# First block's loads split over two queues, one bank and one copy for the last keys' products, first scores moved among the last key products

## The chip, the cores and the metric

The kernel runs on one core of a Trainium2 chip. The metric is the time of one execution in device microseconds; several executions are timed and their median is given. The core has a matrix engine (TensorE; PE in the profile, its weight loads PEld), three elementwise engines (VectorE, DVE; ScalarE, ACT; GpSimd, POOL), a queue processor that issues transfers (SyncE, SP), and 16 transfer (DMA) engines shared by all queues. Engines run their own instruction lists in order and meet through semaphores.

## The reference, cut to what matters

Eight residual steps on x, (2, 512, 128), fp32, with a context of 154 keys of 96 features for each of the two batch entries b:

```
x = x + tanh(g_xattn[0]) * xattn0(layernorm(x), ctx, Wq, Wk, Wv, Wo, bo)    # 16 heads of 64
x = x + tanh(g_ffn[0])   * ffn0(layernorm(x), weight, bias)                 # 8-bit matmul
x = x + tanh(g_xattn[1]) * xattn1(...)                                      # 16 heads of 64, key mask
x = x + tanh(g_ffn[1])   * ffn1(...)                                        # gated mixture of attention heads
...                                                                         # two more pairs
```

The kernel folds the projections of the first two attentions into the keys. For each head h and batch entry it makes G = Wq_h (K_h)^T, so that scores are layernorm(x) G, and VO = V_h Wo_h, so that the output is the sum over heads of P_h VO_h, with P_h the softmax. With 154 keys, VO is stored as the first 128 keys (VOM) and the last 26 keys, padded to 32 (VOR; four heads share the 128 partitions).

## The kernel before, in words

**Key stage** (`pe_pre16`, `act_pre16`, `dve_pre16`, lines 272 to 441). A block n is two heads; blocks 0 to 7 belong to the first attention, 8 to 15 to the second. A pair p is the blocks 2p and 2p+1. On TensorE a pair runs `vo_main(p-1)`, `g(2p)`, `kv(2p+1)`, `vo_rest(p-1)`, `g(2p+1)`, `kv(2p+2)`:

- `kv(n)`: K and V of the block for both batch entries, into banks 0 and 1 (L281, L282; 320 columns, that is 2 x 160 with the padding). ScalarE copies K out (`kt`, L346), VectorE copies V out (`vt`, L421).
- `g(n)`: the two heads' G into banks 2 and 3 (L302). Each head uses 64 of the array's 128 rows. ScalarE copies them out in two copies (`g`, L353).
- `vo_main(p)`: 16 instructions on 64 rows each, into banks 4 and 6 (L314). VectorE copies them out in two copies (`vom`, L427).
- `vo_rest(p)`: 16 instructions on 64 rows and 32 columns, for the last keys; head h of the pair's four goes to partitions 32h to 32h+31 of bank 5 (even h) or bank 7 (odd h) (L324). ScalarE copies them out in four copies of 32 partitions (`vor`, L360). `vo_rest(p)` waits for `vor(p-1)`.

In front of it TensorE runs 13 matmuls on a tile of zeros (`WARM`, L287), and two more after `kv(0)` (`WARM2`, L290). Between the pairs VectorE does parcels of set-up (`dve_setup`, L378: mask, biases, 8-bit weights) and, in the last pairs, the layernorm of the first tile of x (`prepare`: `dve_a_stats`, then GpSimd's `pool_a`, then `dve_a_apply`).

**Loads.** SP issues first ctx with the first half of Wk and Wv (`load96(0, ...)`, L1771), then halves of WqT and Wo of the first attention, and so on; ScalarE issues the rows of biases and gates, the fp32 constants and the mask (L1820 to L1822). `kv(0)` waits for `in_96[0]`, `g(0)` for `in_w0[0]` (L294).

**Attention of the first two layers** (`attention`, L775). A unit u is four heads of one tile of 128 rows of x; step i runs `pe_scores(u=i)`, `dve_max(u=i)`, `act_exp(u=i)`, `dve_norm(u=i-1)`, `pe_turn(u=i-2)`, `act_pt(u=i-2)`, `pe_pv(u=i-3)`. The loops begin at step -4 (VectorE at -2); the negative steps hold the preparation of tile 0, among it `pe_xT` (L700), the transpose of the normalised tile into bank 6, and its copy `act_xT` (L707). `prepare` at step 0 takes the statistics of tile 1, at step 1 it applies them. Scores of even units go to banks 0 and 1, of odd ones to banks 2 and 3.

Of the kernel before, what the change touches and what calls it, by code (L numbers as in the profile page):

```python
# [27 lines left out]
P = 128  # L28
# [50 lines left out]
def build(nc, x, w128, w96, rows, mask, cf32, cbf, out):  # L79
# [106 lines left out]
    in_96 = [sem(f"in_96{i}") for i in range(4)]  # L186
    in_w = [sem(f"in_w{i}") for i in range(4)]
    in_w0 = [sem(f"in_w0_{i}") for i in range(2)]
# [72 lines left out]
    WARM, WARM2 = 13, 2  # L261
# [10 lines left out]
    def pe_pre16(pe):  # L272

        def kv(n):
            l, blk = divmod(n, HEAD2)
            if n >= 1:
                pe.wait_ge(S["kt_sb"], n)
                pe.wait_ge(S["vt_sb"], n)
            if blk % 4 == 0:
                pe.wait_ge(in_96[n // 4], 16 * (3 if n == 0 else 2))  # L280
            pe.matmul(bank[0][:, 0:B * KPAD], wc(f"wk{l}", 128, 128 * blk), wc("ctx"), start=True, stop=True)  # L281
            pe.matmul(bank[1][:, 0:B * KPAD], wc(f"wv{l}", 128, 128 * blk), wc("ctx"), start=True, stop=True).then_inc(S["kv_psum"], 1)  # L282
# [8 lines left out]
        def g(n):  # L291
            l, blk = divmod(n, HEAD2)
            if l == 0 and blk % 4 == 0:
                pe.wait_ge(in_w0[blk // 4], 32)  # L294
            elif blk == 0:
                pe.wait_ge(in_w[1], 16)
# [8 lines left out]
        def vo_main(p):  # L305
            l = p // 4
            pe.wait_ge(S["vt_sb"], 2 * p + 2)
# [20 lines left out]
        for p in range(PAIRS):  # L328
# [4 lines left out]
            if p:  # L333
                vo_rest(p - 1)
            g(2 * p + 1)
            if p + 1 < PAIRS:
                kv(2 * p + 2)
        vo_main(PAIRS - 1)
        vo_rest(PAIRS - 1)

    def act_pre16(act):
        def kt(n):
# [3 lines left out]
            act.activation(keys(n), bank[0][:, 0:B * KPAD].rearrange("p (b k) -> p b k", b=B)[:, :, 0:KEYS], ACT.Copy,  # L346
                           scale=SCALE[n // HEAD2]).then_inc(S["kt_sb"], 1)
# [68 lines left out]
    def dve_pre16(dve):  # L416
        def vt(n):
# [3 lines left out]
            dve.tensor_copy(VT[:, n % 4, :, :], bank[1][:, 0:B * KPAD].rearrange("p (b k) -> p b k", b=B)).then_inc(S["vt_sb"], 1)  # L421
# [7 lines left out]

        vt(0)  # L430
        for p in range(PAIRS):
# [184 lines left out]
    def pe_turn(pe, l, t, g):  # L616
# [3 lines left out]
        if l == 2:  # L620
            pe.wait_ge(S["q_sb"], min(t + 4, TILES))
        for j in range(4):
# [77 lines left out]
    def pe_xT(pe, l, t):  # L700
# [3 lines left out]
        bank6(pe, "xt_sb", a + 1)  # L704
        pe.transpose(bank[6][:, 0:P], xn[:, t % 2, :], ident).then_inc(S["xt_psum"], 1)

    def act_xT(act, l, t):  # L707
# [7 lines left out]
        src = bank[6][:, 0:P]  # L715
# [1044 lines left out]
    with nc.Block() as block:  # L1760
        @block.sync
        def _(sp):
# [8 lines left out]
            load96(0, (0, k0), (k0, 512), (v0, 512))  # L1771

            for i in range(2):
                for name in ("wqT0", "wo0"):
                    lo = W128[name][0] + 512 * i
                    sp.dma_start(w128_sb[:, lo:lo + 512], w128[:, lo:lo + 512]).then_inc(in_w0[i], 16)
# [170 lines left out]
```

## Time and profile before

| | us |
|---|---|
| median of 3 runs | 523.11 (522.12 to 525.65) |
| the profiled execution, its own time | 521.71 |
| span of its trace, first to last instruction | 519.9 |
| TensorE busy in the span | 491.1 |
| VectorE busy | 336.1 |
| ScalarE busy | 271.6 |
| GpSimd busy | 107.8 |

The profiled execution is 1.4 us under the median of the runs. The times in the rows below count from the span's start. An engine's busy share is an average over stages; what a stage costs is seen in the order of time, by which wait ended last. A row of the order of time merges several instructions of one line: its second column is the time from the first start to the last end, and what stands in brackets is how long the engine was idle before it and what released it.

### The profile page before, as it was taken

The page shows a single profiled execution, that of the slowest core. Times are in us where ns is not written, and L with a number is a line of the kernel's source. Part 1 is how long each engine was busy: PE and PEld are TensorE (multiplying, and loading weights), DVE is VectorE, ACT ScalarE, POOL GpSimd, SP SyncE. Part 2 cuts the span into 40 slices and gives each one's busy share as a digit, 9 for nine tenths or more (in the row PEclk, how much of TensorE's full clock was granted, in tenths as well). Part 3 has the DMA queues.
Part 4 walks back from the last instruction along what each step waited for, and adds up shares of the span by engine and source line. Part 5 has one row for each costly group of instructions (what it writes and reads, how often), then busy time and mean ns, then how long its engine had stood idle before and what let it go on. Part 6 is the DMA issues. An engine that isn't in the chain of part 4 may idle for free.

```text
span 519.9 us, 11210 instructions
## 1 busy us (share of the span) xinstructions
PE 491.1 (94%) x4002; PEld 343.8 (66%) x4002; DVE 336.1 (65%) x944; ACT 271.6 (52%) x955; POOL 107.8 (21%) x236
## 2 busy tenths in 40 slices
PE   7999699999999999998999999997999999999986
PEld 3556488888888888877532444885867655566663
DVE  0365578888898888797464443667964455666632
ACT  2576787788877788768201122306855323334431
POOL 1000011111224222310200001634210001344343
DMA  8900400000000000000000000000000000000000
GB/s 235 359 16 2 162 2 1 1 2 2 3 0 2 2 1 3 0 1 1 1 0 1 0 2 0 1 1 3 0 1 2 1 1 1 3 3 2 23 3 22
DMA packets 5287, 11.23 MB, mean 22 GB/s; under 512 B 912, under 2 KB 3312, under 8 KB 4848
## 3 DMA queue, kind: packets, MB, share of 16 engines
q1 hardware_dynamic: 4416, 9.88, 5.9%
q10 hardware_dynamic: 816, 0.64, 0.5%
q8 instruction: 33, 0.54, 0.4%
q14 instruction: 22, 0.18, 0.1%
HBM read 9.99 MB, written 0.52 MB: 20 GB/s over the span
## 4 chain that ended last, share of the span: by engine, by line
PE 80%; DVE 9%; ACT 3%; issue 3%; POOL 2%; DMA 1%; SPq 0%; POOLq 0%; ACTq 0%; DVEq 0%
PE psum L576 13%; PE psum L643 11%; PE psum L623 6%; PE psum L1120 5%; PE psum L1535 4%; PE psum L1610 3%; PE psum L1127 3%; PE psum L1462 3%; PE psum L644 3%; PE psum L1449 3%; PE psum L1075 2%; PE psum L281 2%; PE psum L302 2%; PE psum L1575 2%; PE psum L282 2%
## 5 line engine op out<-in xcount | busy, mean ns | idle before, releaser
L601 ACT ACTIVATE E<-psum,nm 128x154 f32<-128x154 f32 x288 | 110.2, 395 | 48.7 <-DVE nm L591 25.0
L576 PE MATMUL psum<-G,xT 128*128 128x308 f32 x256 | 82.2, 428 | 2.8 <-issue 1.7
L643 PE MATMUL psum<-VOM,PT 128*128 128x128 f32 x576 | 76.4, 275 | 0.5 <-DVE X L662 0.4
L643 PEld LDWEIGHTS psum<-VOM,PT 128*128 128x128 f32 x576 | 70.0, 192 | 1.0 <-DVE X L662 1.0
L601 ACT ACTIVATION_READ_ACCUMULATOR E<-psum,nm 128x1 f32 x288 | 60.4, 210 | 0.0
L613 DVE TENSOR_TENSOR NM<-E,rr 128x512 f32<-128x512 f32 x72 | 50.0, 694 | 2.5
L630 ACT ACTIVATE PT<-psum 128x640 f32<-128x640 f32 x72 | 50.6, 703 | 1.6 <-PE psum L624 1.6
L576 PEld LDWEIGHTS psum<-G,xT 128*128 128x128 f32 x256 | 41.9, 190 | 13.0 <-issue 7.1
L623 PE MATMUL psum<-cf_sb,NM 128*128 128x128 f32 x288 | 43.8, 274 | 4.0 <-ACT PT L630 3.2
L623 PEld LDWEIGHTS psum<-cf_sb,NM 128*128 128x128 f32 x288 | 33.9, 141 | 19.3 <-issue 9.0
L213 POOL TENSOR_SCALAR ve<-mv 128x1 f32<-128x1 f32 x40 | 7.8, 196 | 154.9 <-DVE mv L209 154.0
L586 DVE TENSOR_REDUCE nm<-psum 128x4 f32<-128x616 f32 x40 | 31.8, 796 | 12.2 <-PE psum L576 11.4
L1143 DVE TENSOR_TENSOR w_sb<-YT,psum 128x512 f32<-128x512 f32 x32 | 21.8, 687 | 24.6 <-PE psum L1075 24.3
L1120 PE MATMUL psum<-w_sb 128*128 128x512 f32 x64 | 33.7, 609 | 3.0 <-DVE w_sb L1143 3.0
L1541 DVE TENSOR_REDUCE nm<-psum 128x4 f32<-128x616 f32 x32 | 25.3, 791 | 10.7 <-PE psum L1535 10.4
L586 DVE TENSOR_REDUCE nmr<-psum 128x4 f32<-128x616 f32 x32 | 25.5, 797 | 9.4 <-PE psum L578 8.7
L235 POOL TENSOR_SCALAR vef<-mvf 128x1 f32<-128x1 f32 x32 | 6.5, 202 | 115.6 <-DVE mvf L230 115.6
L1535 PE MATMUL psum<-G,qT 64*128 64x308 f32 x128 | 25.2, 471 | 3.1 <-DVE nm L1541 1.7
L644 PE MATMUL psum<-VOR,PT 128*128 128x128 f32 x144 | 27.8, 275 | 0.0
L421 DVE COPY VT<-psum 128x320 f32<-128x320 f32 x16 | 7.9, 492 | 27.0 <-PE psum L282 26.9
L1075 PE MATMUL psum<-T,cb_sb 96*128 96x512 bf16 x64 | 24.2, 383 | 0.1
L1593 ACT ACTIVATE VOM<-psum 128x1024 f32<-128x1024 f32 x16 | 15.5, 1021 | 16.2 <-PE psum L1577 16.2
(258 smaller groups left out, 953.3 us busy)
## 6 DMA issues: line engine op xcount, KB each, us to landing
w_sb<-in_w SPq DMA_DIRECT2D x1, 2056.0 KB, 7.4
w_sb<-in_w SPq DMA_DIRECT2D x1, 1610.0 KB, 13.9
w_sb<-in_w SPq DMA_DIRECT2D x7, 192.0 KB, 7.2
w_sb<-in_w SPq DMA_DIRECT2D x4, 256.0 KB, 7.2
w_sb<-in_w SPq DMA_DIRECT2D x1, 1024.0 KB, 10.6
cb_sb<-in_cbf SPq DMA_DIRECT2D x1, 992.0 KB, 14.7
X<-in_x SPq DMA_DIRECT2D x1, 512.0 KB, 12.8
rows_sb<-in_rows ACTq DMA_DIRECT2D x1, 396.0 KB, 4.9
```

The source lines that it names most:

```text
L576: mm = pe.matmul(dst, lhs, G[l % 2][:, t // TPB, h:h + 2, :], start=True, stop=(l != 1))
L586: last = dve.tensor_reduce((nmr if l == 1 else nm)[:, u % 2, :].rearrange("p (i h) -> p i h", i=2), psum[:, 2 * (u % 2):2 * (u % 2) + 2, 0 ...
L601: a = act.activation(E[:, u % 2, j, 0:KEYS], sview(u)[j // 2][:, (j % 2) * KEYS:(j % 2 + 1) * KEYS], ACT.Exp, bias=nm[:, u % 2, j:j + 1], ...
L613: dve.tensor_tensor(NM[:, u % 2, :, :], E[:, u % 2, :, 0:P], r.to_broadcast([P, 4, P]), ALU.mult)
L623: pe.transpose(bank[4][:, j * P:(j + 1) * P], NM[:, u % 2, j, :], ident)
L630: act.activation(PT[:, u % 2, :, :], psum[:, 4:6, :].rearrange("p b q -> p (b q)")[:, 0:5 * P].rearrange("p (j q) -> p j q", j=5), ACT.Cop ...
L643: pe.matmul(o, PT[:, u % 2, j, :], VOM[l % 2][:, t // TPB, 4 * g + j, :], start=(g == 0 and j == 0), stop=False)
L644: pe.matmul(o, PT[:, u % 2, 4, :], VOR[l % 2][:, t // TPB, g, :], start=False, stop=(g == UNITS[l] - 1)).then_inc(S["pv"], 1)
L1075: pe.matmul(rbank(r)[:, :], sel, T3[:, (t3 - 1) % 2, :], start=True, stop=True).then_inc(S["r_psum"], 1)
L1120: pe.matmul(bank[4][:, :], w("qk", 128, 128 * e), weighted[r % 4], start=(e == 0), stop=(e == NE - 1))
L1535: mm = pe.matmul(bank[i][:, 0:2 * KEYS], qT[r, t % 2, :], K3[t // TPB][r, 2 * g:2 * g + 2, :], start=True, stop=True)
L1541: dve.tensor_reduce(dst, psum[:, 0:2, 0:2 * KEYS].rearrange("p i (h k) -> p i h k", h=2), AX.X, ALU.max, negate=True).then_inc(S["max3"], 1)
```

## The change

1. **Loads.** SP's first transfers are ctx and the first 128 columns of Wv; ScalarE's queue issues the first 128 columns of Wk, then the first 128 columns of WqT and its columns 128 to 512. The rest follows on SP in smaller pieces. Biases (`rows`), constants and mask move from ScalarE's queue to SP's. WARM goes from 13 to 7.
2. **Columns.** `kv` takes 308 columns instead of 320; the padding of VT is set to zero once by VectorE.
3. **Last keys.** `vo_rest(p)` writes the four heads of a pair to one bank, 5 or 7 by the parity of p; ScalarE copies them out in one copy of 128 partitions; the wait of `vo_rest(p)` is for `vor(p-2)`. The two copies of G become one over two banks.
4. **First scores.** The statistics of tile 0 are taken in pair 4 and applied in pair 5; its transpose goes through bank 1 in pair 6, with a wait for `vt(13)`, and its copy in pair 6 on ScalarE; the V product of `kv(14)` waits for that copy. The scores of unit 0 run ahead of `vo_main(7)`, those of unit 1 behind `vo_rest(7)`; the maxima of unit 0 run ahead of `vom(7)`, its exponentials ahead of `vor(7)`; the statistics of tile 1 follow `vom(7)`. The parcels of set-up run in the order 1, 2, 3, 4, 0. The attention loops begin at step 1 (TensorE at 2).

```diff
-    WARM, WARM2 = 13, 2
+    WARM, WARM2 = 7, 2
...
-            if blk % 4 == 0:
-                pe.wait_ge(in_96[n // 4], 16 * (3 if n == 0 else 2))
-            pe.matmul(bank[0][:, 0:B * KPAD], wc(f"wk{l}", 128, 128 * blk), wc("ctx"), start=True, stop=True)
-            pe.matmul(bank[1][:, 0:B * KPAD], wc(f"wv{l}", 128, 128 * blk), wc("ctx"), start=True, stop=True).then_inc(S["kv_psum"], 1)
+            if n in (0, 1, 4, 8, 12):
+                pe.wait_ge(in_96[(0, 1, 4, 8, 12).index(n)], 48 if n == 0 else 32)
+            ctx = wc("ctx").rearrange("p (b k) -> p b k", b=B)[:, :, 0:KEYS]
+            pe.matmul(bank[0][:, 0:B * KEYS], wc(f"wk{l}", 128, 128 * blk), ctx, start=True, stop=True)
+            if n == 14:
+                pe.wait_ge(S["xt_sb"], 1)
+            pe.matmul(bank[1][:, 0:B * KEYS], wc(f"wv{l}", 128, 128 * blk), ctx, start=True, stop=True).then_inc(S["kv_psum"], 1)
...
-            pe.wait_ge(S["vor_sb"], p)
+            if p >= 2:
+                pe.wait_ge(S["vor_sb"], p - 1)
...
-                    mm = pe.matmul(bank[5 + 2 * (h % 2)][32 * h:32 * h + 32, b * C:(b + 1) * C], VT[r, n % 4, b, P:KPAD],
+                    mm = pe.matmul(bank[5 + 2 * (p % 2)][32 * h:32 * h + 32, b * C:(b + 1) * C], VT[r, n % 4, b, P:KPAD],
...
+            if p == 6:
+                pe.wait_ge(in_c, 32)
+                pe.wait_ge(S["vt_sb"], 14)
+                pe_xT(pe, 0, 0)
             g(2 * p + 1)
             if p + 1 < PAIRS:
                 kv(2 * p + 2)
+        pe.wait_ge(S["vt_sb"], 16)
+        pe_scores(pe, 0, 0, 0)
         vo_main(PAIRS - 1)
         vo_rest(PAIRS - 1)
+        pe.wait_ge(S["g_sb"], 16)
+        pe_scores(pe, 0, 0, 1)
...
-            for j in range(2):
-                a = act.activation(G[l][:, :, 2 * blk + j, :], bank[2 + j][:, 0:B * KEYS].rearrange("p (b k) -> p b k", b=B), ACT.Copy)
-            a.then_inc(S["g_sb"], 1)
+            act.activation(G[l][:, :, 2 * blk:2 * blk + 2, :].rearrange("p b j k -> p j b k"),
+                           psum[:, 2:4, 0:B * KEYS].rearrange("p j (b k) -> p j b k", b=B), ACT.Copy).then_inc(S["g_sb"], 1)
...
-            for h in range(4):
-                r = slice(32 * h, 32 * h + 32)
-                last = act.activation(VOR[p // 4][r, :, p % 4, :], bank[5 + 2 * (h % 2)][r, 0:B * C].rearrange("p (b c) -> p b c", b=B), ACT.Copy)
-            last.then_inc(S["vor_sb"], 1)
+            act.activation(VOR[p // 4][:, :, p % 4, :], bank[5 + 2 * (p % 2)][:, 0:B * C].rearrange("p (b c) -> p b c", b=B),
+                           ACT.Copy).then_inc(S["vor_sb"], 1)
...
+            if p == 6:
+                act_xT(act, 0, 0)
...
+        for half in range(2):
+            act_exp(act, 0, 0, 0, half=half)
         vor(PAIRS - 1)
...
+        dve.memset(VT[:, :, :, KEYS:KPAD], 0.0)
...
             if 2 <= p < 7:
-                dve_setup(dve, p - 2)
-            if p >= 6:
-                prepare(dve, "dve", [0], p - 10)
+                dve_setup(dve, (p - 1) % 5)
+            if p in (4, 5):
+                prepare(dve, "dve", [0], p - 8)
+        dve_max(dve, 0, 0, 0)
         vom(PAIRS - 1)
+        prepare(dve, "dve", [0], 0)
...
-            load96(0, (0, k0), (k0, 512), (v0, 512))
...
+            load96(0, (0, k0), (v0, 128))
+            load96(1, (k0 + 128, 384), (v0 + 128, 384))
+            load0("wo0", in_wo0[0], 0, 512)
+            sp.dma_start(rows_sb[:, :], rows.to_broadcast([P, NROWS])).then_inc(in_rows, 16)
+            load96(2, (k0 + 512, 512), (v0 + 512, 512))
+            load0("wqT0", in_wq0[2], 512, 1024)
+            load0("wo0", in_wo0[1], 512, 1024)
+            load96(3, (k1_, 512), (v1_, 512))
...
+            k0, q0 = W96["wk0"][0], W128["wqT0"][0]
+            act.dma_start(w96_sb[0:CTX, k0:k0 + 128], w96[:, k0:k0 + 128]).then_inc(in_96[0], 16)
+            for i, (at, to) in enumerate(((0, 128), (128, 512))):
+                act.dma_start(w128_sb[:, q0 + at:q0 + to], w128[:, q0 + at:q0 + to]).then_inc(in_wq0[i], 16)
...
-            attention([0, 1], act, "act", -4, 4)
+            attention([0, 1], act, "act", 1, 4)
...
-            attention([0, 1], dve, "dve", -2, 4)
+            attention([0, 1], dve, "dve", 1, 4)
...
-            pe.wait_ge(in_c, 32)
-            attention([0, 1], pe, "pe", -4, 4)
+            attention([0, 1], pe, "pe", 2, 4)
```

Beside these, `pe_turn` of unit 0 waits for the last `vom` and `vor`, and `pe_xT` and `act_xT` use bank 1 for tile 0 of the first layer.

## Rows read from the trace of the kernel before

**Rows 1.** Order of time, 0 to 10 us: start, length, engine, line, output<-input
```profile
0.72 1.32 SPq L1769 DMA_DIRECT2D w_sb<-in_w  x3
1.21 5.70 PE L287 MATMUL psum<-warm 128*128 128x512 bf16 x13 [1.21 <-DVE warm L1838]
...
7.67 0.81 PE L281 MATMUL psum<-w_sb 96*128 96x320 f32 x2 [0.75 <-DMA w_sb<-in_w]
...
8.85 0.60 PE L290 MATMUL psum<-warm 128*128 128x512 bf16 x2
...
9.05 0.43 ACT L346 ACTIVATE KT<-psum 128x308 f32<-128x308 f32 x1 [5.49 <-PE psum L282]
...
9.89 0.79 PE L302 MATMUL psum<-KT,w_sb 64*128 64x308 f32 x4 [0.45 <-DMA w_sb<-in_w]
```

**Rows 2.** The page's transfers: KB each, us from issue to landing
```profile
rows_sb<-in_rows ACTq DMA_DIRECT2D x1, 396.0 KB, 4.9
```

**Rows 3.** Stretches of the start: length, each engine's busy us, PEclk, DMA share, GB/s
```profile
0.00:3.50 3.50, 2.29 (x6) 0.87 (x7) 0.27 (x1) 1.23 (x1) 1.34 (x10) 1.00 0.38 85
3.50:4.00 0.50, 0.50 (x3) 0.15 (x1) 0.00 (x0) 0.06 (x1) 0.00 (x0) 1.00 0.98 273
4.00:5.00 1.00, 1.00 (x3) 0.29 (x2) 0.00 (x0) 0.00 (x0) 0.00 (x0) 1.00 0.97 317
5.00:7.67 2.67, 1.92 (x6) 0.45 (x4) 0.00 (x0) 0.00 (x0) 0.00 (x0) 1.00 1.10 250
```

**Rows 4.** One pair of the key stage: PE, PEld, DVE, ACT, POOL busy us
```profile
26.28:31.75 5.47, 5.47 (x53) 3.23 (x50) 2.66 (x7) 3.73 (x11) 0.00 (x0) 1.00 0.04 16
```

**Rows 5.** The chain that ended last, in one pair: start, length, what
```profile
16.15 0.74 PE psum L281 x2
16.88 0.54 PE psum L282 x2
17.42 0.57 PE psum L324 x16
```

**Rows 6.** Groups by line and shape, 0 to 50 us: busy, mean ns, idle before
```profile
L360 ACT ACTIVATE VOR<-psum 32x256 f32<-32x256 f32 x24 | 8.9, 371 | 0.2
```

**Rows 7.** Order of time, VectorE in pair 6
```profile
43.41 1.29 DVE L427 COPY VOM<-psum 128x512 f32<-128x512 f32 x2
...
44.79 0.49 DVE L421 COPY VT<-psum 128x320 f32<-128x320 f32 x1
```

**Rows 8.** Order of time, from the last pair to the first turned unit
```profile
51.36 1.06 PE L314 MATMUL psum<-w_sb,VT 64*128 64x128 f32 x16
...
52.21 1.52 ACT L360 ACTIVATE VOR<-psum 32x256 f32<-32x256 f32 x4
...
53.67 0.28 DVE L207 BATCH_NORM_STATS2 st<-X 128x6 f32<-128x128 f32 x1
...
53.78 0.64 PE L324 MATMUL psum<-w_sb,VT 64*32 64x128 f32 x16 [1.36 <-ACT VOR L360]
...
54.35 0.33 PE L705 MATMUL psum<-cf_sb,xn 128*128 128x128 f32 x1
54.49 1.54 ACT L360 ACTIVATE VOR<-psum 32x256 f32<-32x256 f32 x4 [0.76 <-PE psum L324]
54.53 0.56 POOL L215 TENSOR_TENSOR rstd<-ve,half 128x1 f32<-128x1 f32 x1
...
56.42 2.31 PE L576 MATMUL psum<-G,xT 128*128 128x308 f32 x8 [1.74 <-issue]
57.74 0.80 DVE L586 TENSOR_REDUCE nm<-psum 128x4 f32<-128x616 f32 x1 [3.57 <-PE psum L576]
58.45 0.34 DVE L219 TENSOR_SCALAR xn<-X,mv,rstd 128x128 f32<-128x128 f32 x1
...
60.20 0.18 DVE L609 RECIPROCAL rr<-rs 128x4 f32<-128x4 f32 x1 [0.62 <-ACT E L601]
...
61.36 0.63 PE L623 MATMUL psum<-cf_sb,NM 128*128 128x128 f32 x4
```

More of the change, by code:

```diff
@@ L185, in build @@
     in_x, in_rows, in_c, in_mask = (sem(n) for n in ("in_x", "in_rows", "in_c", "in_mask"))
-    in_96 = [sem(f"in_96{i}") for i in range(4)]
+    in_96 = [sem(f"in_96{i}") for i in range(5)]
     in_w = [sem(f"in_w{i}") for i in range(4)]
-    in_w0 = [sem(f"in_w0_{i}") for i in range(2)]
+    in_wq0 = [sem(f"in_wq0_{i}") for i in range(3)]
+    in_wo0 = [sem(f"in_wo0_{i}") for i in range(2)]
     out_done = sem("out_done")
@@ L292, in g @@
             l, blk = divmod(n, HEAD2)
-            if l == 0 and blk % 4 == 0:
-                pe.wait_ge(in_w0[blk // 4], 32)
-            elif blk == 0:
+            if n in (0, 1, 4):
+                pe.wait_ge(in_wq0[(0, 1, 4).index(n)], 16)
+            elif n == HEAD2:
                 pe.wait_ge(in_w[1], 16)
@@ L306, in vo_main @@
             l = p // 4
+            if p in (0, 2):
+                pe.wait_ge(in_wo0[p // 2], 16)
             pe.wait_ge(S["vt_sb"], 2 * p + 2)
@@ L345, in kt @@
                 act.wait_ge(S["g_psum"], n - 1)
-            act.activation(keys(n), bank[0][:, 0:B * KPAD].rearrange("p (b k) -> p b k", b=B)[:, :, 0:KEYS], ACT.Copy,
+            act.activation(keys(n), bank[0][:, 0:B * KEYS].rearrange("p (b k) -> p b k", b=B), ACT.Copy,
                            scale=SCALE[n // HEAD2]).then_inc(S["kt_sb"], 1)
@@ L420, in vt @@
                 dve.wait_ge(S["vo_psum"], 2 * (n // 2 - 1))
-            dve.tensor_copy(VT[:, n % 4, :, :], bank[1][:, 0:B * KPAD].rearrange("p (b k) -> p b k", b=B)).then_inc(S["vt_sb"], 1)
+            dve.tensor_copy(VT[:, n % 4, :, 0:KEYS], bank[1][:, 0:B * KEYS].rearrange("p (b k) -> p b k", b=B)).then_inc(S["vt_sb"], 1)
         def vom(p):
@@ L621, in pe_turn @@
             pe.wait_ge(S["q_sb"], min(t + 4, TILES))
+        if u == 0:
+            pe.wait_ge(S["vom_sb"], 16)
+            pe.wait_ge(S["vor_sb"], 8)
         for j in range(4):
@@ L703, in pe_xT @@
         pe.wait_ge(S["lnout"], n + 1)
-        bank6(pe, "xt_sb", a + 1)
-        pe.transpose(bank[6][:, 0:P], xn[:, t % 2, :], ident).then_inc(S["xt_psum"], 1)
+        if a:
+            bank6(pe, "xt_sb", a + 1)
+        pe.transpose(bank[6 if a else 1][:, 0:P], xn[:, t % 2, :], ident).then_inc(S["xt_psum"], 1)
     def act_xT(act, l, t):
@@ L714, in act_xT @@
             act.wait_ge(S["q_psum"], a - 2 * TILES - 1)
-        src = bank[6][:, 0:P]
+        src = bank[6 if a else 1][:, 0:P]
         if l == 1:
@@ L1770, in _, with load0 @@
             k0, v0, k1_, v1_, rest = (W96[n][0] for n in ("wk0", "wv0", "wk1", "wv1", "wk2"))
-            load96(0, (0, k0), (k0, 512), (v0, 512))
[L1773 to L1776, printed above, removed]
-                if i == 0:
-                    load96(1, (k0 + 512, 512), (v0 + 512, 512))
-            load96(2, (k1_, 512), (v1_, 512))
+            def load0(name, sem_, at, to):
+                lo = W128[name][0]
+                sp.dma_start(w128_sb[:, lo + at:lo + to], w128[:, lo + at:lo + to]).then_inc(sem_, 16)
+            load96(0, (0, k0), (v0, 128))
[6 more added lines that the diff above has]
+            load96(3, (k1_, 512), (v1_, 512))
             load(1)
-            load96(3, (k1_ + 512, 512), (v1_ + 512, NW96 - v1_ - 512))
+            load96(4, (k1_ + 512, 512), (v1_ + 512, NW96 - v1_ - 512))
             sp.dma_start(w128_sb[:, 0:W128["wqT0"][0]], w128[:, 0:W128["wqT0"][0]]).then_inc(in_w[0], 16)
             sp.dma_start(X[:, :, :], x.rearrange("b (t p) c -> p (b t) c", p=P)).then_inc(in_x, 16)
+            sp.dma_start(cf_sb[:, :], cf32).then_inc(in_c, 16)
             sp.dma_start(cb_sb[:, :], cbf.bitcast(BF16)).then_inc(in_c, 16)
+            sp.dma_start(mask_u8[:, :, :], mask.rearrange("(t p) k -> p t k", p=P)).then_inc(in_mask, 16)
             load(3)
@@ L1819, in _ @@
         def _(act):
-            act.dma_start(rows_sb[:, :], rows.to_broadcast([P, NROWS])).then_inc(in_rows, 16)
-            act.dma_start(cf_sb[:, :], cf32).then_inc(in_c, 16)
-            act.dma_start(mask_u8[:, :, :], mask.rearrange("(t p) k -> p t k", p=P)).then_inc(in_mask, 16)
+            k0, q0 = W96["wk0"][0], W128["wqT0"][0]
+            act.dma_start(w96_sb[0:CTX, k0:k0 + 128], w96[:, k0:k0 + 128]).then_inc(in_96[0], 16)
+            for i, (at, to) in enumerate(((0, 128), (128, 512))):
+                act.dma_start(w128_sb[:, q0 + at:q0 + to], w128[:, q0 + at:q0 + to]).then_inc(in_wq0[i], 16)
             act.sem_inc(S["exps"], 2)
@@ L1825, in _ @@
             act_pre16(act)
-            act.wait_ge(S["setup_pool"], 1)
-            attention([0, 1], act, "act", -4, 4)
+            attention([0, 1], act, "act", 1, 4)
             for b in range(B):
```

## The prediction

> **What bounds the kernel now.** I read the trace in the order of the change: first its start, then one pair of the key stage, then the passage to the first attention; what follows the first turned units is not edited and only moves with them.
>
> The start waits for transfers. TensorE's 13 matmuls on zeros begin at 1.21 and take 5.70, and `kv(0)` then still waits until 7.67 for its data; `g(0)` starts at 9.89, again released by a transfer [rows 1]. SP had issued the three transfers of `kv(0)` (504 KB) by 2.04 [rows 1], but ScalarE's queue moved the biases at the same time, 396 KB, down 4.9 us after their issue [rows 2]. What the engines moved in all, by rate times length, is 298 KB by 3.5, 435 by 4.0, 752 by 5.0 and 1.42 MB by 7.67 [rows 3].
>
> The key stage is bound by TensorE: in a pair of 5.47 us it is busy for 5.47, ScalarE for 3.73, VectorE for 2.66, and the transfers are over (DMA share 0.04) [rows 4]. The chain runs through K, V and the last keys' product, 0.74, 0.54 and 0.57 [rows 5]. There are seven such pairs in a row.
>
> The passage is bound by waits. `vo_rest(7)` waits 1.36 for the four copies of `vor(6)`, which take 1.52 from 52.21; the transpose of the first tile follows at 54.35; its copy then stands behind four more VOR copies, 54.49 to 56.03; the scores start at 56.42, the maxima at 57.74, and the first probabilities are turned at 61.36 [rows 8].
>
> **The start.** `kv(0)` now needs ctx (120 KB) and two pieces of 48 KB, in front on their two queues; with the first 64 KB of WqT, which shares their time, 280 KB. That much had moved just before 3.5 [rows 3]; with some 0.8 for issue skew and landing, `kv(0)` can go at about 4.3. Seven matmuls on zeros at 5.70/13 = 0.44 each end at 1.21 + 3.07 = 4.28 [rows 1], the same point. Before, `kv(0)` at 7.67 had K copied at 9.48 [rows 1], so `g(0)` could have gone 1.85 after it; 4.28 + 1.85 = 6.13 would be 3.76 earlier than 9.89. But the clock is in between: 0.44 for 512 columns is TensorE's 1.2 GHz level, while the two matmuls at 8.85 take 0.60 together, which is the 2.4 GHz level [rows 1] (the profile's clock column reads 1.00 in all these stretches). Between them the engine had been busy since 1.21. With `kv(0)` at 4.28, its four passes (0.74 + 0.54 = 1.28 at the high level [rows 5]) fall into the low level and may take twice that: `g(0)` at 7.41, a gain of 2.48. The clock is at its high level by 7.67 in the trace, and I let part of `kv(0)` profit: `g(0)` at 7.0, **a gain of 2.9**, bounds 2.5 and 3.8.
>
> The next loads: `kv(1)` and `g(1)` need 288 and 192 KB more, 760 KB in all, moved by 5.0 [rows 3], and are due after 7.5. On SP the biases (396 KB) now stand behind Wo's first half and ahead of the loads of `kv(4)`: 1.42 MB by 7.67 [rows 3] covers them, and ScalarE first reads them in pair 1. The constants and the mask move behind x on SP; they are wanted in pair 6, and the transfers were over by 26.28 [rows 4]. SP issues 21 transfers ahead of its first wait instead of 18, at 0.44 each (1.32 for three [rows 1]), 1.3 more, on a queue that is then far ahead. The cover of all of these is the key stage's 5.47 per pair; without it each would cost its landing. POOL's queue is not touched.
>
> **Columns.** 12 of 320 columns go, in each product: 12/320 of 0.54 is 0.02 [rows 5]; two products in each of 15 blocks (`kv(0)` is counted above) give **0.6**, bounds 0 (if weight loads set the pace) and 0.6. The memset of VT's padding is a short one before VectorE's first wait, which then idles: nothing.
>
> **Copies on ScalarE.** Four VOR copies of 0.371 [rows 6] become one, two of G one. In the pairs ScalarE has 1.7 us to spare [rows 4], so this gives nothing there; it counts in the passage only.
>
> **Last keys in one bank.** The 16 instructions take 0.57 of the chain [rows 5]. They are laid on two halves of the array's rows and four strips of its columns, and run beside one another: the 16 of `vo_main`, with as many columns to stream but only two at a time, take 1.06 [rows 8]. No row shows two row halves writing one bank. The ends are no change, and one at a time: twice 1.06, that is 2.12, 1.55 more per pair, 10.9 over the seven pairs in the chain. I take no change, since the four heads still go to four separate sets of 32 partitions and pairs of them share a bank already (rival 2 keeps the other end). The Trainium skill speaks against it ("TensorEngine Tiling (Array Packing)", Restrictions and Gotchas, Gotcha 1): different row tiles cannot access the same PSUM bank at the same time. Followed to the letter, the halves would go in turn and the sum would be that of rival 2; no run here shows it yet.
>
> **Pair 6.** The transpose comes in, 0.33 [rows 8], and a wait for `vt(13)` with it. That copy ends at 45.28 behind `vom(5)`, which ran from 43.41 with no gap in front of it [rows 7]; the apply of tile 0, 0.34 [rows 8], is now ahead of `vom(5)`, so `vt(13)` ends near 45.55, while `g(13)` used to start at about 45.3, when `vo_rest(5)` was through. Behind TensorE's wait stand `g(13)` and the whole key stage. **A loss of 0.6**, bounds 0.3 and 0.8. The V product of `kv(14)` waits for the tile's copy, which has `g(13)` and the K product, over 1.2 us, as cover.
>
> **The passage.** From 51.36, where `vo_main(7)` started [rows 8]: the scores of unit 0 take half of 2.31, to 52.55; the maxima 0.80, to 53.4; `vo_main(7)` ends at 53.6 and `vom(7)` takes 1.29 [rows 7], to 54.95. The statistics of tile 1 then need 1.42 from the first instruction to POOL's result (53.67 to 55.09), apply 0.34, the maxima of unit 1 0.80, to 57.6; normalising unit 0 takes from 60.20 to 61.36, 1.16, to the turn: 58.8 instead of 61.36 [rows 8]. The exponentials of unit 0 end near 55 and no longer decide. **A gain of 2.6**, bounds 2.0 (if unit 1's exponentials hold the next turn longer than before) and 2.9. So the stall at ScalarE goes, and VectorE is late next: it stands for POOL while unit 1's maxima wait behind it.
>
> **The sum.** 2.9 + 0.6 - 0.6 + 2.6 = 5.5. The profiled execution goes from 521.7 to 516.2; the median, 1.4 above it, from 523.1 to **517.6**. The bounds added up give 3.7 to 7.0, that is 516.1 to 519.4.
>
> **Rivals.**
>
> 1. *The clock stays low longer*, because seven matmuls on zeros and a stretch with waits do not raise it. For: all 5.70 us of the dense start ran at the low level [rows 1]. Against: the two pauses before 9.89 did not lower it again [rows 1]. One `kv` (1.28) and one `g` (about 0.7) more at half pace cost 2.0: 519.6.
> 2. *Slower: the one bank makes the row halves take turns.* It decides from the first pair on, at `vo_rest`, and costs the 10.9 above: 517.6 + 10.9 = 528.5. Its sign turns once each `vo_rest` takes over 0.8 more (5.5/7). For: before, the halves were kept to different banks in all three products. Against: separate partitions.
> 3. *The small pieces move badly.* At half the rate of [rows 3] 280 KB are there at 4.4, `kv(0)` at 5.3, and `kv(1)` is held at its 760 KB too: some 1.8 back, 519.4.
> 4. *The passage gains nothing* since VectorE's queue, filled with the first maxima, makes unit 1 as late as before: 520.2.
>
> **How the numbers follow.** About 1%, 5.2 us, is what a measurement of this kernel tells from no change; it divides at 517.9. The forecast gets 0.70 with 516.1 to 519.4 as its own range; its start term has more room towards a gain than away, so 0.46 of it lies under 517.9 and 0.24 above. Rival 1 has 0.10, rival 3 0.07, rival 4 0.06, all within 1%; rival 2 0.07, of which 0.06 is slower by over 1%. Faster 0.46, same 0.48, slower 0.06. The range 515.9 to 520.6 leaves out rival 2 and some of the tails.
>
> **What would show it.** In the order of time after: `kv(0)` near 4.3 and `g(0)` near 7.0, with its passes' length telling the clock; a pair of about 5.4; 16 products of the last keys in 0.57, not 2; in pair 6 TensorE released by `vt(13)` just before the transpose; unit 0's scores right behind `g(15)`, and VectorE idle for POOL before the second apply; 2.6 less from `g(15)` to the first turn. I am wrong if `vo_rest` is longer, if the pairs before 15 us run at half pace, or if the first turn is not at least 2 us closer to `g(15)`.

## The result, and the profile after

The changed kernel takes 515.02 us (median of 4 runs, 514.84 to 515.54) against 523.0 (4 runs, 522.12 to 525.65): a ratio of 0.9841, 95% interval 0.9805 to 0.9877. It is faster by more than 1%. The forecast was 517.6, with a range of 515.9 to 520.6; the time lies 0.9 under the low end. Two executions of the kernel before (529.75 and 529.86 us) stood in a slower state of the chip and are left out of the ratios and of the counts by clock below.

| | before | after |
|---|---|---|
| profiled execution, us | 521.71 | 514.84 |
| its span, us | 519.9 | 513.0 |
| `g(0)` starts | 9.89 | 6.08 |
| `g(15)` starts | 50.74 | 46.81 |
| first and second unit turned | 61.36, 63.98 | 54.84, 57.12 |
| from the second turn to the end of the span | 455.9 | 455.9 |

The last line makes the rest simple: what lies behind the second turn (the transposes of unit 1's probabilities) is as long as before, so the whole difference of the two traces, 6.9, is made before it.

The start in order of time (start, length, engine, line, output and input; the idle time before it in brackets), against [rows 1]:

```profile
0.72 1.79 SPq L1792 DMA_DIRECT2D w_sb<-in_w  x4
0.73 0.42 ACTq L1849 DMA_DIRECT2D w_sb<-in_w  x1
...
1.21 3.14 PE L291 MATMUL psum<-warm 128*128 128x512 bf16 x7 [1.21 <-DVE warm L1866]
...
3.73 0.74 PEld L283 LDWEIGHTS psum<-w_sb 96*128 96x128 f32 x2 [0.28 <-DMA w_sb<-in_w]
4.15 0.80 PE L283 MATMUL psum<-w_sb 96*128 96x308 f32 x2
...
4.79 0.68 PE L286 MATMUL psum<-w_sb 96*128 96x308 f32 x2
...
5.31 0.60 PE L294 MATMUL psum<-warm 128*128 128x512 bf16 x2
...
6.08 0.79 PE L306 MATMUL psum<-KT,w_sb 64*128 64x308 f32 x4 [0.17 <-ACT KT L361]
```

`kv(0)` no longer waits for data behind the zeros (its weights are loaded from 3.73), and its passes take 0.80 and 0.68, as long as any later product: they run at the high level of TensorE's clock, 2.4 GHz. The trace's clock record has the rise at 4.39, just behind the start of `kv(0)`. The two zeros behind it take 0.60. `g(0)` is 3.81 earlier.

One pair on the chain that ended last, against [rows 5], and the same pair as a stretch (length; PE, PEld, DVE, ACT and POOL busy; clock, DMA share, GB/s), against [rows 4]:

```profile
17.69 0.72 PE psum L283 x2
18.41 0.52 PE psum L286 x2
18.93 0.57 PE psum L331 x16
```

```profile
16.08:21.46 5.38, 5.38 (x50) 3.21 (x50) 2.25 (x4) 2.70 (x7) 0.00 (x0) 1.00 1.11 304
```

Each product is 0.02 shorter, and the 16 products of the last keys take 0.57 in one bank as in two. The transfers still run here (DMA share 1.11), and delay nothing: two pairs later, from 26.84, a pair takes 5.38 as well, at a DMA share of 0.05.

Two lines of the kernel before that [rows 8] do not hold, `g(15)` and the second turn:

```profile
50.74 0.79 PE L302 MATMUL psum<-KT,w_sb 64*128 64x308 f32 x4
...
63.98 0.63 PE L623 MATMUL psum<-cf_sb,NM 128*128 128x128 f32 x4 [0.84 <-ACT PT L630]
```

Pair 6 and the passage after, in order of time, against these and [rows 7, 8]:

```profile
39.43 1.28 DVE L443 COPY VOM<-psum 128x512 f32<-128x512 f32 x2
...
40.63 0.47 DVE L437 COPY VT<-psum 128x308 f32<-128x308 f32 x1
...
41.20 0.30 PE L728 MATMUL psum<-cf_sb,xn 128*128 128x128 f32 x1 [0.15 <-issue]
...
46.81 0.79 PE L306 MATMUL psum<-KT,w_sb 64*128 64x308 f32 x4
...
47.53 1.30 PE L595 MATMUL psum<-G,xT 128*128 128x308 f32 x4
...
48.88 0.80 DVE L605 TENSOR_REDUCE nm<-psum 128x4 f32<-128x616 f32 x1 [2.06 <-PE psum L595]
...
49.98 1.29 DVE L443 COPY VOM<-psum 128x512 f32<-128x512 f32 x2 [0.30 <-PE psum L320]
...
51.18 0.28 DVE L208 BATCH_NORM_STATS2 st<-X 128x6 f32<-128x128 f32 x1
51.19 0.40 ACT L372 ACTIVATE VOR<-psum 128x256 f32<-128x256 f32 x1
...
52.74 0.35 DVE L220 TENSOR_SCALAR xn<-X,mv,rstd 128x128 f32<-128x128 f32 x1 [1.06 <-POOL rstd L216]
53.00 0.79 DVE L605 TENSOR_REDUCE nm<-psum 128x4 f32<-128x616 f32 x1
53.14 0.33 PE L728 MATMUL psum<-cf_sb,xn 128*128 128x128 f32 x1 [1.41 <-DVE xn L220]
...
54.84 0.66 PE L645 MATMUL psum<-cf_sb,NM 128*128 128x128 f32 x4 [0.33 <-DVE NR L633]
...
57.12 0.63 PE L645 MATMUL psum<-cf_sb,NM 128*128 128x128 f32 x4 [0.34 <-ACT PT L652]
```

TensorE waits 0.15 ahead of the moved transpose, which takes 0.30: a loss of 0.45 (the copy `vt(13)` that it waits for ends at 41.10). The scores of unit 0 stand right behind `g(15)`; one VOR copy takes 0.40 instead of 1.54. VectorE now stands 1.06 for POOL, and TensorE 1.41 for VectorE. From `g(15)` to the first turn it is 8.03 instead of 10.62, to the second 10.31 instead of 13.24.

The stretch from `g(0)` to `g(15)` takes 40.73 instead of 40.85; with the loss of 0.45 in it, the shorter products gave 0.57. So the traces give 3.81 + 0.57 - 0.45 + 2.93 = 6.9, against 5.5 predicted. But the medians moved by 8.0, and the experiments ask where the other 1.1 comes from too.

### The profile page after: what moved, and what is told of

Its sections match the earlier page's. It is cut to its first block, busy times and chain, and to the rows that moved or that the text cites. A ratio compares the mean times of both kernels' runs of the same rounds, so it can differ in the third digit from the quotient of the medians.

```text
span 513.0 us, 11164 instructions
## 1 busy us (share of the span) xinstructions
PE 488.1 (95%) x3996; PEld 343.1 (67%) x3996; DVE 335.8 (65%) x945; ACT 261.7 (51%) x915; POOL 107.8 (21%) x236
## 4 chain that ended last, share of the span: by engine, by line
PE 82%; DVE 9%; issue 3%; ACT 3%; POOL 2%; POOLq 0%; ACTq 0%; DVEq 0%
PE psum L595 13%; PE psum L665 11%; PE psum L645 6%; PE psum L1143 5%; PE psum L1558 4%; PE psum L1633 3%; PE psum L1150 3%; PE psum L1485 3%; PE psum L666 3%; PE psum L1472 3%; PE psum L1098 2%; PE psum L283 2%; PE psum L306 2%; PE psum L1598 2%; PE psum L320 2%
## 5 line engine op out<-in xcount | busy, mean ns | idle before, releaser
L216 POOL TENSOR_TENSOR rstd<-ve,half 128x1 f32<-128x1 f32 x40 | 22.1, 552 | 3.3
```

## The experiments

The runs stand in four groups, each on one chip and with the kernel before beside it; a ratio is to the kernel before in the same group, and medians of two groups compare less well. Besides the medians the table has, from each profile, the start of `g(0)`, the times from `g(15)` to the first turn and from the second turn to the end, and where the trace's clock record shows half clock, the low level of 1.2 GHz (behind the first rise, the last 3 us left out). The two profiles with tile 1 earlier have no clock record; there the lengths show no half clock behind the start. The mean granted clock of an execution that is named below counts those last microseconds too: the second profile of the changed kernel has 0.997 only from half clock in its last 2.8 us.

| run | median, us (n) | ratio, 95% interval | `g(0)` | `g(15)` to turn | rest | half clock |
|---|---|---|---|---|---|---|
| loads alone | 523.51 (12) | 1.0003 (0.998 to 1.0026) | 7.27 | 11.13 | 456.1 | 55.0 to 58.4 |
| no loads | 518.78 (12) | 0.9933 (0.9911 to 0.9956) | 10.86 | 8.02 | 455.9 | 7.8 to 21.5 |
| no early scores, old set-up order | 520.51 (12) | 0.9946 (0.992 to 0.9971) | 7.02 | 8.87 | 455.8 | 30.2 to 33.6 |
| two banks | 515.28 (4) | 0.9855 (0.9826 to 0.9885) | 6.10 | 8.02 | 455.8 | none |
| loads and order | 520.25 (12) | 0.9946 (0.9922 to 0.997) | 7.20 | 10.98 | 457.4 | 54.8 to 58.3, 433.7 to 437.1 |
| no early scores | 516.52 (6) | 0.9878 (0.9853 to 0.9902) | 7.19 | 8.87 | 455.9 | none |
| the repeat (see below) | 520.30 (11) | 0.9929 (0.9899 to 0.9959) | 6.79 | 11.75 | 455.9 | 53.5 to 56.9 |
| tile 1 earlier | 514.62 (6) | 0.9843 (0.9819 to 0.9867) | 7.19 | 6.86 | 455.9 | none |
| one queue | 515.73 (6) | 0.9855 (0.9807 to 0.9903) | 7.01 | 8.03 | 455.9 | none |
| tile 1 earlier, 6 zeros | 514.59 (6) | 0.982 (0.9774 to 0.9866) | 6.77 | 6.86 | 455.9 | none |
| before again | 522.33 (12) | 0.9963 (0.9929 to 0.9998) | 9.80 | 12.11 | 457.5 | 55.2 to 62.0, 437.5 to 440.9 |
| after again | 515.52 (6) | 0.9845 (0.9798 to 0.9893) | 6.74 | 8.02 | 455.9 | none |
| loads, order and zeros | 518.88 (6) | 0.9935 (0.992 to 0.995) | 6.51 | 10.61 | 455.9 | none |
| after, 13 zeros | 516.54 (6) | 0.9895 (0.9873 to 0.9916) | 8.14 | 8.01 | 456.2 | 57.1 to 60.5 |
| before, zeros | 521.53 (11) | 0.9996 (0.9973 to 1.0019) | 9.64 | 10.62 | 455.9 | none |

### The parts of the change

**Loads alone**: the kernel before with the change's loads.

```
-    WARM, WARM2 = 13, 2
+    WARM, WARM2 = 7, 2
...
-            load96(0, (0, k0), (k0, 512), (v0, 512))
...
+            load96(0, (0, k0), (v0, 128))
+            load96(1, (k0 + 128, 384), (v0 + 128, 384))
```

> The kernel before with the loads part alone (order, pieces, two queues, 7 matmuls on zeros instead of 13). Theory 1 (the start term was mis-sized because the clock rose during kv(0)): g(0) starts at 6.1 to 6.8 depending on when the clock rises, the rest of the trace is that of the kernel before, and the time is 3.2 to 3.8 us under the kernel before. Theory 2 (the start gave only the forecast 2.9 and something else moved the rest): g(0) at 7.0, 2.9 us under. If the runs of the kernel before lie above its profiled execution because of its waits for loads, the runs here scatter by under 1 us and the median gains more than the trace, about 4.5 us.

Neither theory: no gain in the median, though `g(0)` is 2.6 earlier. The passage is 0.5 longer than before, with its scores at half clock in part, and the set-up pieces of VectorE are still in the old order. The profile fell on the fastest run, 519.93; ten of the 12 have a mean clock under 0.995. The runs scatter over 5 us though `kv(0)` does not wait for its data, so that wait is not needed for the scatter of the kernel before.

**No loads**: the changed kernel with the old loads and 13 zeros.

```
-    WARM, WARM2 = 7, 2
+    WARM, WARM2 = 13, 2
...
-            load96(0, (0, k0), (v0, 128))
...
+            load96(0, (0, k0), (k0, 512), (v0, 512))
```

> The changed kernel with the loads part undone. Theory 1: g(0) back at 9.9, the time 3.2 to 3.8 us over the changed kernel, so about 3.1 us under the kernel before, and runs that scatter as those of the kernel before. Theory 2: 2.9 us over the changed kernel.

As theory 1 has it, the time is 3.8 over the changed kernel. The passage gains the same 2.6 without the loads, and 11 of the 12 runs have a mean clock of 0.997 or more. The profile fell on the other one, the longest, 524.71; TensorE in order of time shows why it is long:

```profile
7.73 1.32 PE L282 MATMUL psum<-w_sb 96*128 96x308 f32 x2 [1.98 <-DMA w_sb<-in_w]
...
16.45 1.40 PE L282 MATMUL psum<-w_sb 96*128 96x308 f32 x2
...
21.69 0.79 PE L282 MATMUL psum<-w_sb 96*128 96x308 f32 x2
```

Behind a wait of 1.98 for the loads of `kv(0)` the clock is halved from 7.8 to 21.5, with TensorE nearly full; the same K product takes 1.32 and 1.40, and 0.79 afterwards.

**No early scores, old order**: the changed kernel without the early scores, and with VectorE's set-up pieces as before.

```
-                dve_setup(dve, (p - 1) % 5)
-            if p in (4, 5):
-                prepare(dve, "dve", [0], p - 8)
-        dve_max(dve, 0, 0, 0)
+                dve_setup(dve, p - 2)
...
```

> The changed kernel with the early first scores undone (transpose, scores, maxima, exponentials and statistics back behind the key stage; one bank and one copy kept). Theory 1 (the two parts remove the same wait, so either gives nearly all of the passage): vo_rest(7) follows vo_main(7) without a wait, one VOR copy of 0.39 stands ahead of the copy of the transposed tile, the first turn comes within 0.3 us of the changed kernel's, and the time is within 0.5 us of it. Rival (the parts add): the early scores carry the forecast 2.6 less 0.6 of pair 6, and the time is 2.0 us or more over the changed kernel.

Neither theory, as this undid two things at once. VectorE and TensorE in order of time:

```profile
26.59 0.48 DVE L390 TENSOR_SCALAR maskb<-mask_u 128x616 bf16<-128x616 uint8 x1 [3.67 <-DMA mask_u<-in_mask]
26.99 1.28 DVE L429 COPY VOM<-psum 128x512 f32<-128x512 f32 x2
```

```profile
28.75 0.76 PE L283 MATMUL psum<-w_sb 96*128 96x308 f32 x2 [2.20 <-issue]
```

The mask, near the end of SP's queue now, holds VectorE for 3.67 in pair 2, and the copies behind it hold TensorE for 2.20. So the new order of the set-up, which has no term in the prediction, is what makes the later mask free. Of the passage the part on the last keys alone (one copy, and banks that alternate, so that TensorE waits for the copy of two pairs ago) gives 10.62 - 8.87 = 1.75.

**Two banks**: the changed kernel with the last keys in two banks, four VOR copies and two of G.

```
-                    mm = pe.matmul(bank[5 + 2 * (p % 2)][32 * h:32 * h + 32, b * C:(b + 1) * C], VT[r, n % 4, b, P:KPAD],
+                    mm = pe.matmul(bank[5 + 2 * (h % 2)][32 * h:32 * h + 32, b * C:(b + 1) * C], VT[r, n % 4, b, P:KPAD],
```

> The changed kernel with the last keys' products back in two banks, four VOR copies and two copies of G, early scores kept. Theory 1: vo_rest(7) waits for vor(6) again, but beside VectorE's chain, so the time is within 0.5 us of the changed kernel, and the 16 products take the same 0.57 in either form. Rival (the copies carry the passage): 1.4 us or more over the changed kernel.

As theory 1 has it, the same time, and 8.02 from `g(15)` to the first turn. The group of the last keys, 10 to 44 us, first of this kernel, then of the changed one (busy, mean ns):

```profile
L330 PE MATMUL psum<-w_sb,VT 64*32 64x128 f32 x96 | 3.8, 274 | 0.0
```

```profile
L331 PE MATMUL psum<-w_sb,VT 64*32 64x128 f32 x96 | 3.8, 274 | 0.0
```

Rival 2 is out. And with the scores early, the copies are hidden however many they are.

**Loads and order**: the first run with the set-up order of the change.

```
-                dve_setup(dve, p - 2)
+                dve_setup(dve, (p - 1) % 5)
```

> The kernel before with the change's loads and, unlike the run with the loads alone, with VectorE's set-up pieces in the change's order (the one that waits for the mask last), so that the late mask stalls nothing. The passage to the first attention is the old one, with its idle stretches of TensorE. Theory 1 (the loads are worth 2.6 to 3.8 us at the start, and the run with the loads alone lost them to the late mask and to a lowered clock): about 521.3 - 3.8 = 517.5 where the clock stays high, up to 518.7 with one stretch of 3.4 us at half clock (about 1.2 us); median 517.5 to 519.5. Rival (the earlier start is lost again at the passage, whatever the order): 521 or more.

Between the two theories: against the loads alone, in another group, the order gives some 3 us. But none of the 12 runs has a mean clock of 1.00, eight have one under 0.995, and the profile has half clock in the passage and again from 433.7, far behind the edited part (rest 457.4, 1.5 more).

**No early scores**: the changed kernel without the early scores, with the set-up order of the change kept.

> The changed kernel with the early scores alone undone: statistics, transpose and scores of unit 0 back behind the key stage, but the set-up pieces in the change's order. Theory 1 (one copy per pair had by itself taken most of the passage, 10.62 to about 8.9, and the early scores the rest, 8.9 to 8.0, less the 0.45 that they cost in pair 6): 515.0 + 0.9 - 0.45 = about 515.5 at a high clock, and up to 516.7 where the waits of the passage lower it once. Rival (the early scores carry the passage by themselves, 2 us and more): 517 or more.

As theory 1 has it: the passage is 8.87 to the first turn and 11.49 to the second, so the early scores carry 0.84 and 1.18 of it, and the part on the last keys 1.75. From `g(0)` to `g(15)` it is 40.29, which is 0.44 less than in the changed kernel and bears out the loss in pair 6. The median, 516.52, lies at the upper end of what was expected, though five of the six runs have a mean clock of 1.00; in the profile `g(0)` comes at 7.19.

**One queue**: ScalarE's three first loads issued by SP, in front.

```
-            load96(0, (0, k0), (v0, 128))
+            load96(0, (0, k0), (k0, 128), (v0, 128))
+            load0("wqT0", in_wq0[0], 0, 128)
+            load0("wqT0", in_wq0[1], 128, 512)
```

> The changed kernel, with the three first loads of ScalarE's queue (two of WqT, one of K's weights) issued by SP instead, in front. Theory (the gain of the start comes from the order and the size of the first loads; the second queue counts little, since seven matmuls on zeros run until 4.15 anyway): SP issues two transfers of kv(0) and then WqT's, kv(0) at 4.15 to 4.6, median 515.0 to 515.5. Rival (the two queues carry it, because one queue issues each transfer 0.44 after the other and the engines move them in turn): kv(0) 0.8 or more later than 4.15, 516 or more.

`kv(0)` starts at 4.15 here too. The median is that of the changed kernel beside it (515.73 and 515.52), though 0.2 over the expected range. The weights of `kv(0)` are loaded at 3.85 instead of 3.73, ahead of the end of the zeros: the order and size of the first loads count, and the second queue is hidden behind the zeros.

### The clock

**Before again**, **after again**: unchanged.

> The kernel before, unchanged, for more executions and another profile. Theory 1 (many executions of the kernel before have stretches of 3.4 us at half clock, which the first profile happened not to have): about half of the runs with a granted clock under 0.998, and those at 0.99 some 3 us above those at 1.00; a profile with such a stretch shows it at one of TensorE's waits, in the first 8 us or in the passage to the first attention, 51 to 61 us. Rival: no low stretch there, or low ones only in the later, unedited part, so that the change could not have removed them.

> The changed kernel, unchanged, for more executions and another profile. Theory 1 (where the clock rises in the first 8 us differs from execution to execution, and apart from that nothing lowers it): granted clock 0.997 or more in all runs, times from 514.7 to 515.8; the profile has g(0) between 6.0 and 7.2, and the span moves with it. Rival (it too has executions with lowered stretches, and the first four runs were lucky): a third of the runs or more under 0.995 and over 516.

Eight of the 12 new executions of the kernel before have a mean clock under 0.998; the two at 0.99 lie some 2.6 over the four at 1.00. Its second profile (span 522.9 instead of 519.9) shows where. TensorE in order of time:

```profile
53.69 0.64 PE L324 MATMUL psum<-w_sb,VT 64*32 64x128 f32 x16 [1.36 <-ACT VOR L360]
54.26 0.33 PE L705 MATMUL psum<-cf_sb,xn 128*128 128x128 f32 x1
56.33 4.45 PE L576 MATMUL psum<-G,xT 128*128 128x308 f32 x8 [1.74 <-issue]
```

and two stretches of it (columns as above; the clock is the last number but two):

```profile
54.00:57.40 3.40, 1.66 (x16) 1.04 (x8) 0.08 (x1) 1.78 (x5) 0.75 (x2) 0.68 0.62 184
57.40:62.70 5.30, 5.05 (x12) 2.91 (x11) 2.81 (x6) 2.65 (x14) 0.45 (x1) 0.56 0.65 279
```

The same two waits as in [rows 8], and from 55.2, within the second, to 62.0 the clock is halved: the scores of units 0 and 1 take 4.45 instead of 2.31, the passage 12.11 instead of 10.62. A second stretch at half clock, from 437.5, lies far behind the edited part and costs another 1.5. The waits ahead of it are short:

```profile
435.08 0.79 PE L1535 MATMUL psum<-G,qT 64*128 64x308 f32 x4 [0.64 <-DVE nm L1541]
437.33 1.27 PE L1535 MATMUL psum<-G,qT 64*128 64x308 f32 x4 [0.55 <-ACT qT L750]
```

Of 83 executions of the kernel before that stood beside the experiments, 14 had a mean granted clock of 1.00 (median 521.50), 31 of 0.996 or 0.997 (522.52), 14 of 0.993 or 0.994 (523.22), and 24 of 0.99 or less (524.71). Of the ten of the changed kernel six have 1.00 and four 0.997; nine lie between 514.84 and 515.76, one at 518.10, for which nothing on record gives the reason. So executions with a mean clock under 0.995 are frequent with the old passage (38 of 83, and 21 of 35 in the three runs that put the change's loads to it) and rare with the new one (none of the changed kernel's ten, and three of 40 in the six other runs that have its early scores).

**The repeat**: matmuls on zeros were meant for the passage's waits, but the trace holds none of them (a later function named `fill` took the place of the one that issues them), so that it repeats the loads and the order.

```
+        fill(pe, 3, 5)
         vo_rest(PAIRS - 1)
...
+                    fill(eng, 3, 6)
```

> The run with the loads and the order, and besides 18 matmuls on zeros where TensorE idles in the old passage (before the last product of the last keys, before and after the first scores); they write banks that nothing reads then. Theory (a part of what the medians gained is a clock that the waits of the passage lowered in many executions): the granted clock is 0.997 or more in every run, the executions lie closer together, and the median is at or under that of the run without the filling, 517.5 to 518.5. Rival (the clock has no part in it): nothing gained, or 0.5 to 1.5 us lost, since matmuls on zeros stand in front of real ones.

It tells nothing of the zeros; as a repeat it agrees (520.30 and 520.25), with half clock in the passage again.

**Loads, order and zeros**: the same, with the matmuls there (5, 6, 4 and 3 in four places).

> The run with the loads and the order, now really with the 18 matmuls on zeros in the old passage's idle stretches: 5 before the last product of the last keys, 6 before the first scores, 4 behind the second, 3 before the third (the run meant for this had none in its trace). Theory (the waits of the passage lower the clock): no stretch at half clock between 45 and 65 us, the scores of unit 0 and 1 in 2.3 to 2.5 instead of 4.0 and more, the second turn at 60.3 to 60.9 instead of 61.69 and 62.05, and a median 0.8 to 1.5 under that of the loads and the order, 518.7 to 519.5. Rival (the clock falls there for another reason, the change of work for one): the low stretch stays and the median is 520.3 or more.

```profile
49.26 1.03 PE L275 MATMUL psum<-warm 128*128 128x512 bf16 x4 [0.18 <-issue]
...
51.18 1.46 PE L275 MATMUL psum<-warm 128*128 128x512 bf16 x6
53.08 2.31 PE L585 MATMUL psum<-G,xT 128*128 128x308 f32 x8 [0.44 <-issue]
```

As the theory has it: no half clock in the passage, scores in 2.31, and three of six runs at a clock of 1.00, where none of the 23 of the two kernels without the zeros had it. None of the six is under 0.995, against 11 of the 23. The median is 1.4 lower, in another group; the ratios' intervals overlap.

**Before, zeros**: the same 18 in the kernel before, and nothing else.

> The kernel before with the same 18 matmuls on zeros in its passage, and nothing else. Theory (the waits of the passage account for a part of the executions at a granted clock of 0.99): no stretch at half clock between 50 and 64 us in the profile, fewer runs at 0.993 and less, and a median nearer to that of the runs at 1.00, 521.3 to 522.3, against 522.3 to 523.8 for the kernel before. Rival (the zeros are in the way of real work, or the clock falls elsewhere): 523 or more, as many runs at 0.99.

Six of the 11 runs have a clock of 1.00, against 14 of 83 without the zeros, and one is under 0.995, against 38 of 83; ten lie at 521.17 to 523.53, one at 527.67. The median is 1.0 under that of the kernel before in its group (522.51); the interval of the ratio, 0.9973 to 1.0019, does not show it as a gain. The six at 1.00 are no faster than those of before (521.48 and 521.50): what the zeros change is how many executions are lowered.

**After, 13 zeros**: the changed kernel with as many zeros at the start as before.

```
-    WARM, WARM2 = 7, 2
+    WARM, WARM2 = 13, 2
```

> The changed kernel with 13 matmuls on zeros ahead, as before, instead of 7. Theory (the clock rises at a moment of the execution, 4.4 to 7.2 us from the start, that six more zeros do not bring forward): where it rises at 4.4, the 13 end at about 5.4 and kv(0) starts 1.2 later; where it rises at 7, they end at 6.9 but kv(0) then runs at full pace: 7.0 + 1.85 = g(0) at 8.2 to 8.8 against 7.2. In the median 1.0 to 1.6 us over the changed kernel, 516.1 to 517. Rival (the dense zeros raise the clock and keep it up better): at or under 515.2.

A loss of 1.0 to 1.5: `kv(0)` starts at 6.33, its passes take 0.68 each, and six more zeros do not pay for the 2.2 they take. Its profile also shows half clock from 57.1, 1.9 behind the wait of 1.40 that the changed passage still has: the change shortens the waits, it does not rule the drop out.

### A further step

**Tile 1 earlier**, and **with 6 zeros**: VectorE's statistics and apply of tile 1 move into pairs 6 and 7.

```
-            if p in (4, 5):
-                prepare(dve, "dve", [0], p - 8)
+            if p in (4, 5, 6, 7):
+                prepare(dve, "dve", [0], (-4, -3, 0, 1)[p - 4])
...
-        prepare(dve, "dve", [0], 0)
...
```

> The changed kernel, with tile 1's statistics one pair earlier still (in pair 6) and its apply in pair 7, so that VectorE doesn't stand 1.06 us for POOL before the second apply. Theory (the passage is bound by VectorE after the change, as the forecast said): the second maxima follow the last VOM copies directly and the stays shrink by 1.0 to 1.3 us, 513.7 to 514.2. Rival (the last keys' copies or the exponentials hold the second turn anyway): 515.0, as the changed kernel.

> The run with tile 1's statistics and apply earlier, and six matmuls on zeros instead of seven, since the trace of the changed kernel has the weights of kv(0) loaded at 3.73, 0.42 before the seventh ends. Theory: kv(0) at 3.75 to 3.9 and 0.3 less than the run with seven where the clock rises at the same moment, 513.9 to 514.6; where it rises late (about 7.2) kv(0) is at half pace for longer and half of the 0.4 is lost. Rival (the data of kv(0) come at 4.1 in other executions, TensorE waits, and the clock rises later): 514.6 or more.

The wait for POOL goes; the first turn comes 6.86 after `g(15)`, 1.17 less, as expected. The median, 514.62, is over the expected 513.7 to 514.2 all the same, and the first profile's span is only 0.1 shorter than that of the changed kernel, since this execution started as follows (the last fence is the same stretch, columns as above):

```profile
4.15 1.23 PE L283 MATMUL psum<-w_sb 96*128 96x308 f32 x2
5.18 1.23 PE L286 MATMUL psum<-w_sb 96*128 96x308 f32 x2
6.21 1.06 PE L294 MATMUL psum<-warm 128*128 128x512 bf16 x2
7.19 0.79 PE L306 MATMUL psum<-KT,w_sb 64*128 64x308 f32 x4
```

```profile
4.15:7.19 3.04, 3.04 (x7) 1.29 (x5) 0.48 (x1) 0.43 (x1) 0.00 (x0) 1.00 0.93 278
```

Same code, same start of `kv(0)` as in the changed kernel, but at the low level: `g(0)` at 7.19 instead of 6.08. With six zeros `kv(0)` starts at 3.72, as expected, and the median is 514.59, at the upper end of the expected range and the lowest of all; its runs (513.61 to 515.48) overlap those of the changed kernel, so a gain over that one is likely and not shown.

## Why the prediction was wrong

The direction and the mechanisms held; the time is 2.6 lower than the forecast. The step that failed is the last one, from the profile to the median; the gain of the traces, 6.9, is above the forecast 5.5 but within the bounds of the sum, 3.7 to 7.0. By the steps:

- **From the profile to the median: wrong.** The forecast carried "the median, 1.4 above it" over whole to the time after, as a fixed addition without bounds. After the change the median is 0.2 above the profiled execution, which makes 1.2 of the miss; with 1.4 over the profiled 514.84 the median would have been 516.2, in the range. What the later executions show in its place is half clock in the old passage, which the first profile of the kernel before did not happen to have (its scores take 2.31). The runs with zeros bear out that the waits of that passage do it, and the change shortens them. From the median of the executions at a mean clock of 1.00, 521.50, the traces' gain (5.7 to 6.9 by where `g(0)` falls, see the next step) leads to 514.6 to 515.8, and nine of the ten executions of the changed kernel lie there. Two things stay open. The clocks of the executions behind the first median are on record for the profiled one alone, and where an execution that was not profiled was lowered is not. And the second stretch at half clock, near 435 us, lies in unedited work; whether the change makes it rarer is not known.
- **The start: the mechanism right, the size not in this execution.** `kv(0)` came at 4.15 (4.3 forecast). The 0.8 for issue skew and landing came from no row; the weights of `kv(0)` were loaded at 3.73, so the end of the zeros set the start, and with six zeros it came at 3.72. "I let part of `kv(0)` profit: `g(0)` at 7.0" was 0.9 short, as the clock rose with the start of `kv(0)` (the upper bound, 3.8, was met). Over the eleven profiles with the new loads and seven zeros `g(0)` lies between 6.08 and 7.27, at 7.01 in the middle: the value was good for the kernel, and that the first profile had 6.08 is luck. What moves the rise within this span is not settled.
- **The columns: right.** They gave 0.57 for 0.6.
- **Last keys in one bank: right**, 0.57 and no change. The Trainium skill ("TensorEngine Tiling (Array Packing)", Restrictions and Gotchas, Gotcha 1) says that different row tiles cannot access the same PSUM bank at the same time. The measurement shows no cost of it here: two row halves wrote one bank, on separate sets of partitions, in the time that two banks take.
- **Pair 6: right**, 0.45 for 0.6: 0.30 for the transpose and 0.15 of waiting, where I had 0.33 and 0.27.
- **The passage: right to the first turn, 0.3 short by the second.** 2.59 for 2.6; VectorE is late next, by the wait for POOL that was named, and taking that wait away gives another 1.17. I stopped counting at the first turn, though the second is where the old and the new order run level: it gained 2.93. That "the stall at ScalarE goes" has two reasons that overlap: the part on the last keys gives 1.75 alone, and the early scores 2.6 without it.
- **What has no term in the sum**: the order of VectorE's set-up. The prediction relied on it (the mask is "wanted in pair 6") and was right to put the late mask at nothing, but only because of it; in the old order the moved mask costs TensorE a stall of 2.20.

None of the rivals came about (rival 2 fell with the two banks). Rival 1 looked to the clock, but in the kernel after; the clock decided in the kernel before.

## What to carry to other kernels

Before a profile is taken for a kernel, look at the granted clock of all its runs: where they differ, its median can hold lowered stretches that the profile does not show, and a change that shortens TensorE's waits can gain them besides what the trace promises. Follow a moved passage until old and new run level, not to its first instruction. A load that is moved back is free only if its reader is moved back too.

## What the runs showed of the hardware

- Where the clock record has no entry the clock column reads 1.00; at the start only the lengths tell it (the K product in 1.23 in the stretch 4.15 to 7.19 above, with 1.00 beside it).
- The rise in the first microseconds differs from execution to execution of the same work: by the record at 4.39 in one profile of the changed kernel, at 5.73 in the other.
- At the start, in the key stage and in the passage the lowered clock follows waits of 1.4 to 2.2 us of a TensorE that is otherwise full, in some executions and not in others, and then stays low while TensorE works (from 55.2 to 62.0 in one profile, from 7.8 to 21.5 in another). Such waits are not needed for it: from 437.5 it is low behind waits of 0.64 and 0.55.
- Eighteen matmuls on zeros in the waits of the old passage change how many executions are lowered: one of 11 has a mean clock under 0.995, against 38 of 83 without them.
- Sixteen products from two halves of the array's rows write one bank, on separate sets of 32 partitions, in the time that two banks take (274 ns for the mean one in both forms).
